# Zeroing masked exponentials of the causal diagonal tiles on POOL instead of adding mask products on PE

**Trace summary.** How to read it: one execution, slowest core, us unless ns; L and a number is a source line. 1 busy time by engine, 2 the same in 40 slices (tenths; PEclk the granted TensorE clock), 3 DMA queues, 4 the chain that set the end, 5 groups by cost and what they waited for, 6 DMA issues and landing times.

```text
span 1341.8 us, 20414 instructions
## 1 busy us (share of the span) xinstructions
PE 1155.1 (86%) x6774; PEld 612.7 (46%) x6774; DVE 1059.7 (79%) x2048; ACT 872.2 (65%) x1558; POOL 293.5 (22%) x402
## 2 busy tenths in 40 slices
PE   6598888894888986858888888889998999999997
PEld 3222232232567752311111111113777777787876
DVE  7688888846889859399899999894887787777786
ACT  6366666663312222718888888887776787887885
POOL 5445100013001010320000000221133333333323
PEclk9699999997799988959999999999998999999999
DMA  5111111102000000010101111000102212121120
GB/s 155 40 29 36 36 33 35 31 7 65 1 0 0 0 1 0 14 37 19 29 21 32 23 27 27 23 6 6 64 1 75 53 33 64 33 44 52 32 72 24
DMA packets 61377, 42.92 MB, mean 32 GB/s; under 512 B 41079, under 2 KB 50426, under 8 KB 59098
## 3 DMA queue, kind: packets, MB, share of 16 engines
q1 hardware_dynamic: 61274, 41.63, 12.5%
HBM read 23.83 MB, written 1.18 MB: 19 GB/s over the span
## 4 chain that ended last, share of the span: by engine, by line
PE 54%; DVE 19%; ACT 13%; issue 10%; DMA 1%; SPq 1%; POOL 0%; DVEq 0%; ACTq 0%; POOLq 0%
PE PS L672 15%; PE PS L646 6%; ACT PB L1214 6%; PE PS L868 5%; PE PS L1002 4%; PE PS L1004 4%; PE PS L1003 4%; PE PS L621 4%; DVE HML L1926 3%; ACT HMH L1419 2%; ACT XH L1416 2%; DVE X L1739 2%; DVE NMA L1583 2%; PE PS L860 1%; PE PS L569 1%
## 5 line engine op out<-in xcount | busy, mean ns | idle before, releaser
L1214 ACT ACTIVATE PB<-PS 128x512 f32<-128x512 f32 x476 | 258.3, 594 | 50.5 <-PE PS L646 37.7
L1926 DVE TENSOR_TENSOR HML<-XH,HMH 128x512 fp32r<-128x512 f32 x256 | 198.6, 791 | 80.6 <-ACT HMH L1419 77.9
L672 PE MATMUL PS<-PB,VA 128*32 128x512 f32 (+3 forms) x1792 | 253.2, 563 | 0.0
L1416 ACT ACTIVATE XH<-PS,B 128x512 f32<-128x512 f32 x256 | 182.5, 713 | 40.0 <-PE PS L1004 38.2
L1219 ACT ACTIVATE PB<-PS 128x1024 f32<-128x1024 f32 (+1 forms) x192 | 149.7, 813 | 86.1 <-PE PS L656 84.6
L1419 ACT ACTIVATE HMH<-PS,B 128x512 fp32r<-128x512 f32 x256 | 183.9, 718 | 0.0
L1568 DVE TENSOR_REDUCE NMA<-PS 128x2 f32<-128x1024 f32 x128 | 156.9, 1225 | 31.7 <-PE PS L615 29.4
L1568 DVE TENSOR_REDUCE NMB<-PS 128x2 f32<-128x1024 f32 x128 | 155.7, 1216 | 0.0
L2276 POOL TENSOR_TENSOR hT<-hT,HX 128x512 f32<-128x512 f32 x64 | 96.7, 1510 | 268.8 <-DVE HX L1935 268.7
L1580 DVE CUSTOM_DVE_ANT_0 HX<-PS,CAUSAL 128x128 f32<-128x128 f32 (+3 forms) x256 | 115.5, 488 | 30.5 <-PE PS L621 28.5
L646 PE MATMUL PS<-QT,KT 64*128 64x512 bf16 x476 | 94.0, 387 | 48.3 <-ACT PB L1214 48.3
(11 more groups left out here) (299 smaller groups left out, 1818.9 us busy)
## 6 DMA issues: line engine op xcount, KB each, us to landing
PB<-chosen SPq DMA_DIRECT2D x16, 1024.0 KB, 4.8
KT<-KP SPq DMA_DIRECT2D x192, 32.0 KB, 2.0
QT<-QP SPq DMA_DIRECT2D x192, 32.0 KB, 2.0
hT<-OT SPq DMA_DIRECT2D x64, 32.0 KB
X<-in_L_attn_x SPq DMA_DIRECT2D x2, 512.0 KB, 5.0
CSV<-in_rope SPq DMA_DIRECT2D x1, 1024.0 KB, 7.6
QT<-ZERO SPq DMA_DIRECT2D x32, 32.0 KB, 2.0
QT<-NMT SPq DMA_DIRECT2D x64, 6.0 KB
```

Source lines behind the costliest of these rows:

```text
L672: last = mm(PS[c0:c0 + 32, 6 + l, q0:512], VA[:, v0:v0 + 32], PB[:, 2 * (j % 2) + half, a, q0:512], start=j == 0, stop=j == (3 if l == 0 a ...
L1214: A(PB[:, 2 * (j % 2) + half, a, :], PS[:, single_at["s", n, a] % 3, :], ACT.Exp).then_inc(s["exp_done1"], 1)
L1416: A(HMF[:, f, :], PS[:, 2 + f, :], ACT.Gelu_apprx_tanh, bias=B1[:, e, f:f + 1])
L1926: V.tensor_tensor(HML[:, at, :], HMF[:, f, :], HMH[:, at, :].bitcast(F32), ALU.subtract).then_inc(s["g_lo"], 1)
```

**Starting point.**

| | before |
|---|---|
| median of 3 runs | 1343.75 us |
| profiled execution, its own time | 1343.55 us |
| span in the profile | 1341.8 us |
| PE busy | 1155.1 us, 86% |
| DVE busy | 1059.7 us, 79% |
| ACT busy | 872.2 us, 65% |
| POOL busy | 293.5 us, 22% |

**Computes.**

```python
def _L0_attn_ref(x, Wq, Wk, Wv, Wo):           # H = 16 heads, Dh = 8, S = 1024
    q, k = _rope((x @ Wq.T).reshape(B, S, H, Dh), (x @ Wk.T).reshape(B, S, H, Dh))
    v = (x @ Wv.T).reshape(B, S, H, Dh)
    scores = jnp.einsum('bqhd,bkhd->bhqk', q, k) * scale
    causal = jnp.triu(jnp.ones((S, S), dtype=bool), k=1)
    scores = jnp.where(causal, -jnp.inf, scores)
    attn = jax.nn.softmax(scores, axis=-1)
    out = jnp.einsum('bhqk,bkhd->bqhd', attn, v).reshape(B, S, H * Dh)
    return out @ Wo.T
...
h = _layernorm(x) * (1 + ca) + sa
x = x + ga * _L0_attn_ref(h, ...)              # causal attention, the stage of the change
h = _layernorm(x) * (1 + cb) + sb
x = x + gb * _L0_ffn_ref(h, ...)               # attention over heads and 8 gated experts
...                                            # second block: full attention, 4 rounds of 4 experts
```

**Change tried.** PE's four mask matmuls on each diagonal tile are left out, so that the exponential of a masked score is taken as it is (the maximum that is subtracted still leaves masked scores out). After ACT's exponential of a diagonal tile POOL sets the masked entries of PB to zero with one affine_select over 128 x (2 x 128) floats, and PE's product with the values waits for that (semaphore `first_cut`). POOL's other work of this stage is cut into pieces, each put behind one of these selects. The tile of mask constants (ISB) and 640 columns of the constant input go.

```diff
@@ def scores(u, g): @@
-                    diag = l == 0 and j >= 4 * half
                     last = [mm(PS[:, 2 * (n % 2) + a, q0:512], KT[64 * a:64 * a + 64, r, P * j:P * j + P],
-                               QT[64 * a:64 * a + 64, r, 512 * half + q0:512 * half + 512], start=True, stop=not diag) for a in range(2)]
-                    if diag:
-                        for h in range(2):
-                            last = [mm(PS[:, 2 * (n % 2) + a, q0:q0 + P], ISB[64 * a:64 * a + 64, 0, h, :],
-                                       ISB[64 * a:64 * a + 64, 2, h, :], start=False, stop=h == 1) for a in range(2)]
+                               QT[64 * a:64 * a + 64, r, 512 * half + q0:512 * half + 512], start=True, stop=True) for a in range(2)]
@@ def values(u, j): @@
                     pe.wait_ge(s[f"exp_done{l}"], exps(known) if l else known)
+                    if l == 0:
+                        pe.wait_ge(s["first_cut"], u * TB + j + 1)
@@ pool @@
-            Q.tensor_copy(IDB[:, :], IDF)
-            Q.tensor_copy(ISB[:, :, :, :].rearrange("p k h n -> p (k h n)"), CST[:, C_IS:C_IS + 6 * P]).then_inc(s["masks_ready"], 1)
+            Q.tensor_copy(IDB[:, :], IDF).then_inc(s["masks_ready"], 1)
...
-                for v in range(U):
+                def split_maxima(v):
                     pool.wait_ge(s[f"nm_ready{l}"], v + 1)
...
-                    if l == 0 and v < 2:
-                        rotated(6 + v)
-                        rest(6 + v)
-                        lowest(6 + v)
-                    if l == 0 and v == 2:
-                        spread_products()
-                    if l == 0 and v == 3:
-                        final_rows(0)
-                    if l == 0 and v == 4:
+                def cut(u, j):
+
+                    g = sched[0][0].index((j // 4, j, P * (j % 4)))
+                    pool.wait_ge(s["exp_done0"], u * len(sched[0][0]) + g + 1)
+                    tile = PB[:, 2 * (j % 2) + j // 4, :, P * (j % 4):P * (j % 4) + P]
+                    Q.affine_select(tile, tile, [[0, 2], [1, P]], ALU.is_ge, 0.0, base=0, channel_multiplier=-1).then_inc(s["first_cut"], 1)
+
+                def beside(u, j):
+
+                    n = (0, 1, None, 2, None, 3)[j] if j < 6 else None
+                    if u == 0 and j in (1, 3):
+                        (rest if j == 1 else lowest)(6)
+                    if u == 0 and 4 <= j < 7:
+                        rotated(7, (j - 4,))
...
+                    if u == 2:
+                        spread_products(n)
+                    if 3 <= u < 6 and 4 * u - 12 + n < 11:
+                        final_row(0, 4 * u - 12 + n)
...
+                    if u == 8:
+                        gated_experts(n)
+
+                if l == 0:
+                    split_maxima(0)
+                    rotated(6)
+                    for u in range(U):
+                        for j in range(TB):
+                            cut(u, j)
+                            if j == 2 and u + 1 < U:
+                                split_maxima(u + 1)
+                            beside(u, j)
+                for v in range(U if l else 0):
+                    split_maxima(v)
```

More of the change, by code:

```diff
@@ L39 @@
 BF16 = mybir.dt.bfloat16
-C_ID, C_HM, C_REP, C_TIE, C_MSK, C_BLK, C_IS, C_MQ, C_MS, C_R3, C_HC = \
-    0, 128, 144, 272, 288, 296, 424, 680, 936, 1192, 1320
-C_END = 1336
+C_ID, C_HM, C_REP, C_TIE, C_MSK, C_BLK, C_MQ, C_R3, C_HC = 0, 128, 144, 272, 288, 296, 424, 552, 680
+C_END = 696
 VPAD = 24
@@ L86, in build @@
         IDB = sb("IDB", [P, P], BF16)
-        ISB = sb("ISB", [P, 3, 2, P], BF16)
         ONES = sb("ONES", [1, P])
@@ L233, in logits_bank @@
             return {0: 6, 2: 1}.get(x, 0)
-        names = """ct_loaded keys_filled first_loaded masks_ready rows_psum small_loaded later_loaded experts_loaded weights_transposed weights_copied
+        names = """ct_loaded keys_filled first_cut first_loaded masks_ready rows_psum small_loaded later_loaded experts_loaded weights_transposed weights_copied
             rep_ready bd_ready w3_ready w3_copied wr_ready rope_loaded silu_exp silu_ready mod_ready mod_rows_copied
@@ L907, in heads @@
                 pe.wait_ge(s["later_loaded"], NLATER)
-                pe.wait_ge(s["wux_ready"], 1)
+                pe.wait_ge(s["wux_ready"], 2)
                 turn("h", 0)
@@ L2083, in _, with spread_products @@
                 last.then_inc(s["ln_xhat"], 1)
[L2085 to L2090, removed]
+            def spread_products(part):
+                if part == 0:
+                    plink(Q.memset(BD[:, :, :], 0.0))
+                    plink(Q.memset(BSX[:, :, :], 0.0))
+                    pool.wait_ge(s["weights_copied"], 3)
+                if part in (1, 2):
+                    n = part - 1
                     for m in range(2):
@@ L2097, in spread_products, with final_row @@
                                       BS5[0:1, c:c + 3].unsqueeze(1).broadcast_to([1, H, 3]))
[L2098 to L2106, removed]
+                if part == 3:
+                    Q.tensor_tensor(SVB[:, :], CST[:, C_HC:C_HC + H], SPREAD[:, 10 + HD:11 + HD].broadcast_to([P, H]), ALU.mult)
+                    Q.tensor_tensor(WQB[:, :, :], to3(CST[:, C_HC:C_HC + H], HD),
+                                    SPREAD[:, 10:10 + HD].unsqueeze(1).broadcast_to([P, H, HD]), ALU.mult).then_inc(s["bd_ready"], 1)
+            def final_row(l, n):
+                m = MODR[:, l, :, (0, 3, 2)[n // 5], :]
+                if n == 0:
+                    pool.wait_ge(s["mod_rows_copied"], l + 1)
+                if n == 10:
+                    plink(Q.tensor_scalar(m, m, 1.0, None, ALU.add))
+                    pool.sem_inc(s["rows_final"], 1)
+                elif n % 5 == 0:
                     plink(Q.tensor_scalar(SGN, m, 0.0, 2.0, ALU.is_ge, ALU.mult))
+                elif n % 5 == 1:
                     plink(Q.tensor_scalar(SGN, SGN, -1.0, None, ALU.add))
+                elif n % 5 == 3:
+                    plink(Q.tensor_scalar(m, m, 0.25, None, ALU.max))
+                else:
                     plink(Q.tensor_tensor(m, m, SGN, ALU.mult))
[L2110 to L2113, removed]
             def output_weights(l):
@@ L2118, in output_weights, with latent_ones, latent_weights, laid @@
                 last.then_inc(s["wog_ready"], 1)
-            def latent_weights():
+            def latent_ones(half):
                 pool.wait_ge(s["wog_ready"], 1)
-                plink(Q.memset(LT[L:L + 1, :], 1.0))
+                plink(Q.memset(LT[L:L + 1, S * half:S * half + S], 1.0))
+            def latent_weights(v, part):
                 pool.wait_ge(s["later_loaded"], NLATER)
[L2124 to L2128, removed]
+                def laid(ap):
+                    return ap.rearrange("p (d h) -> p h d", h=H) if v == 0 else ap.rearrange("p (h d) -> p h d", h=H)
+                up = WUB[:, P:3 * P].rearrange("p (h e) -> p h e", h=H)
+                if part == 0:
@@ L2129, in latent_weights @@
                     Q.tensor_copy(laid(WUX[:, v, 0:P]), WUB[:, 0:P].rearrange("p (h d) -> p h d", h=H))
-                    Q.tensor_copy(laid(WUX[:, v, P:2 * P]), up[:, :, 0:HD])
+                    plink(Q.tensor_copy(laid(WUX[:, v, P:2 * P]), up[:, :, 0:HD]))
+                else:
                     Q.tensor_copy(WUX[:, v, 2 * P:3 * P].rearrange("p (h d) -> p h d", h=H), up[:, :, HD:2 * HD])
                     last = Q.tensor_copy(laid(WQX[:, v, :]), FW[:, 0, :].rearrange("p (h d) -> p h d", h=H))
-                last.then_inc(s["wux_ready"], 1)
+                    last.then_inc(s["wux_ready"], 1)
+                    pool.wait_ge(s["wux_ready"], v + 1)
@@ L2134, in latent_weights, with temperature, gated_experts @@
+            def temperature():
                 Q.tensor_scalar(WT[:, 4, :], WT[:, 4, :], TEMP[:, 0:1], None, ALU.mult).then_inc(s["temp_ready"], 1)
                 Q.tensor_scalar(BCOL[:, 2:3], BCOL[:, 2:3], TEMP[:, 0:1], None, ALU.mult).then_inc(s["temp_ready"], 1)
-            def gated_experts():
+            def gated_experts(n):
+                b, e = n // 2, slice(4 * (n % 2), 4 * (n % 2) + 4)
                 pool.wait_ge(s["experts_loaded"], 16)
-                for b in range(B):
-                    last = Q.tensor_tensor(WEG[:, b, :, :], WE[:, :, :], MODR[:, 0, b, 3, :].unsqueeze(1).broadcast_to([P, E0, D]), ALU.mult)
-                last.then_inc(s["weg_ready"], 1)
+                last = Q.tensor_tensor(WEG[:, b, e, :], WE[:, e, :], MODR[:, 0, b, 3, :].unsqueeze(1).broadcast_to([P, 4, D]), ALU.mult)
+                if n == 3:
+                    last.then_inc(s["weg_ready"], 1)
@@ L2167, in lowest, with rotated @@
                     Q.tensor_tensor(part(l, i, 2), src, part(l, i, 1), ALU.subtract).then_inc(s[f"parts_ready{l}"], 1)
-                def rotated(i):
+                def rotated(i, parts=range(3)):
                     g, x = tiles[0][i]
@@ L2175, in rotated @@
```

(50 more changed lines are left out.)

**Outcome.** About level: a run takes 0.45% more time than it did.

The changed kernel takes 1348.29 us, the median of 20 runs (1340.53 to 1351.02), against 1343.7 us for the kernel before in the same session (20 runs, 1334.5 to 1344.93). The ratio is 1.0045 with a 95% interval of 1.0027 to 1.0063: slower by 3.6 to 8.5 us. Runs of one and the same kernel spread over some 11 us and go with the mean granted clock of the run (the share of full speed that PE was given): of 29 later runs of the kernel before, with a median of 1339.12 us, those near 1335 us have a granted clock of 0.954, those near 1344 us one of 0.945 to 0.947. So the cause is looked for in the stage of the change, where two traces can be laid over each other, and not in the whole time alone.

The account below looks back on a forecast made before the run. PE was taken to pace key tiles 4 to 7, waiting mostly for DVE before that. Losing 0.8 against 0.6 us gained, 0.2 us in 16 units, gave 3 us, plus 1 us side work: 1347 us, range 1329 to 1364.

Parts of the forecast that it names:

- the selects against the mask products: Attention, each of 16 units: 0.8 us lost to selects against 0.6 us gained, 0.2 us a unit, 3 us slower.
- POOL's side work: Attention, a few units: POOL's other work delays selects there and adds about 1 us in all.
- the places of the waits: Values products of key tiles 4 and 6 wait for the select, 0.35 and 0.45 us; tiles 0 to 3 hide it.
- What the mask products give: Attention's diagonal tiles: removal frees PE 1.7 us a unit, only 0.6 us shortens it; the rest becomes waits for DVE.
- What the selects cost: Between exponential and values product: a select of 0.73 to 0.85 us plus about 0.1 us handing over loses 0.8 us a unit.
- The other side: Select takes about 0.4 us, both waits vanish, up to 0.8 us a unit gained, 1331 us; faster by over 0.5%: chance 0.28.

**Why the prediction came out right, and where its terms were wrong.**

The kernel became 0.45% slower (interval 0.27 to 0.63%), 1343.7 to 1348.29 us. The prediction said 1347 us, as 3 us for the selects against the mask products and 1 us for POOL's side work. The direction and the places of the waits were right. That the total was right to about a microsecond is luck: the two terms together measured 1.7 us (1.0 and 0.7), and half or more of the 5.0 us by which the attention grew in the trace is a cause that the prediction doesn't have.

**What the mask products give.** The attention runs in 16 units; a plain unit is one in which POOL has no side work. The prediction held that of the 1.7 us of PE work in a unit only 0.6 us would shorten it, since DVE has 12.4 us of work in the unit's 15.1 us. The direction was right, the size three times too large. With mask products and selects both left out a plain unit took 14.90 us against 15.08 us: 0.18 us. DVE reduces from three banks in turn, and PE's next maxima product waits for a bank at nearly every step; a PE that is done earlier waits longer (with the change, DVE ended 32.5 us of its idle time ahead of these products in the attention, against 26.0 us before). Of the 0.18 us, 0.11 us came from the one step behind the values product of key tile 4 (1.42 to 1.31 us), which PE sets, and 0.05 us from the step after it.

**What the selects cost.** The prediction took a select as 0.73 to 0.85 us, from POOL operations of another kind on 256 columns, with 0.1 us of handing over, and the loss as 0.8 us in a unit. The select took 0.41 us and the handing over 0.2 us, 0.62 us in all from the exponential's end to the start of the values product. Put in beside the mask products it cost 0.29 us a unit (15.37 against 15.08 us), without them 0.24 us (15.14 against 14.90). The places were right: only ahead of the values products of key tiles 4 and 6. There the product had started 0.51 and 0.44 us behind the exponential before, and the prediction's own sum with 0.62 us gives 0.11 + 0.18 = 0.29 us, as measured. With each select done twice, 0.48 us longer, the unit grew by 0.96 us, twice that. Both terms were too large, and their difference, predicted as 0.2 us in a unit, was 0.06 us, about 1 us over 16 units.

**The other side.** The prediction's way to a faster kernel was a select of about 0.4 us, with which both waits would vanish and 0.8 us a unit be gained, 1331 us. The select did take 0.41 us, and the kernel was slower all the same. The condition came true and the conclusion failed: with both hand-overs it is 0.62 us, more than the 0.51 and 0.44 us that were free, and there were never 0.8 us to gain, only 0.18 us.

**POOL's side work.** The prediction gave it 1 us. Over the 15.14 us of a plain unit, units 3, 4, 6 and 7 took 0.06 to 0.13 us more, unit 8 0.29 us more. In unit 8 a 1.27 us product of POOL (201.37 to 202.64 us) stands ahead of the select of key tile 6, and the values product starts 0.78 us behind the maxima's product instead of 0.50 us. Together that is 0.7 us against the predicted 1 us. Unit 0, where POOL has side products too, took 0.4 us more than before (17.05 against 16.67 us); with neither mask products nor selects it took 16.00 us, so there the mask products were worth 0.7 us and the selects with POOL's side work cost 1.05 us.

**What was missing.** The main part of the measured loss in the trace is none of these: the last unit took 15.94 us instead of 13.10 us, 2.8 of the attention's 5.0 us. PE had half clock (1.2 GHz) from 296 to 303 us, inside that unit. The kernel before has full clock from 72 us, in its first unit, to 310.8 us, behind its attention. A second trace of the changed kernel showed the same, 15.99 us, a second one of the kernel before again 13.10 us, and with the last two units put back as before the unit took 13.10 us at full clock and the attention was 3.1 us shorter. With every select done twice the last unit took 13.40 us at full clock. With one select it should take no more, so half clock accounts for at least 2.5 us; this is worked out, as no trace has the changed kernel's last unit at full clock. The rest of its loss, and the 0.37 us of unit 14 (14.95 against 14.58 us), go with a stretch in which DVE has no maxima left to reduce (in the window from 289 to 296 us it was idle), so that the selects stand open; they were not measured by themselves. The Trainium skill (TensorE: Matmul & The Clock Gate, Part 1) says that a block sets PE's clock by how busy PE has been recently, and names two states, 1.2 and 2.4 GHz; the traces agree on the two states, with stretches at a granted clock of 1.0 and 0.5 and none between. That the half clock comes early with the change and not without is what these four traces and the one with the last two units as before show; by which property of the change is open, since with twice the selects PE was idle for longer (busy 4.73 to 5.63 us of 7, against 5.71 and 6.73 us before the fall) and kept its clock.

So the main cause of the measured loss: of the 5.0 us by which the attention grew, 2.5 us or more are 7 us of half clock in its last unit. The rest is that the gain that was there to have was 0.18 us in a unit, because DVE sets the pace, and the selects' 0.24 us, with 0.7 us for POOL's side work, more than used it up. The 0.9 us by which the changed kernel's trace is behind at the first exponential is not steady: in the second traces it is 0.2 us ahead (65.0 against 65.2 us). Open is whether the early half clock comes in every run of the changed kernel: 4 of its 20 runs took 1340.5 to 1342.5 us, at a granted clock of 0.949 to 0.950, and no trace of such a run was taken. Its lowest time is 6.0 us above the lowest of the kernel before (1340.53 against 1334.5) and its highest 6.1 us above the highest (1351.02 against 1344.93), which points to a loss in all its runs but doesn't show it. Open is also how much of the whole difference is the run's granted clock outside the attention, which moves a run by more than the change does: at a clock of 0.945 the changed kernel took 1348.1 us on average (8 runs) against 1345.1 us for 5 later runs of the kernel before, 3.0 us more, and the early half clock itself lowers that mean clock.

**What to carry to other kernels.**

Before taking work from the busiest engine, look at what its next instruction waits for at each step: here PE was busy 87% of the stage and yet of the twelve steps of a unit one gave 0.11 us, the next 0.05 us and the others almost nothing. A task moved to an idle engine is free only as far as its duration with both hand-overs fits into the time between producer and consumer: here 0.62 us against 0.51 and 0.44 us cost 0.29 us in a unit, and what came on top of that, 0.48 us at each of two places, counted in full. Doubling the task shows in one run at how many places it stands open. Count a stage's last unit apart from the others: its limits differ, and the clock may too. And where runs of one kernel fall into groups by granted clock, compare runs with the same one: the kernel with neither mask products nor selects had the same median as the kernel before within 0.3%, and was 4 us faster at either clock.

**What the hardware showed that was not expected.**

POOL's affine_select on 128 x 256 floats in place takes 0.41 us; it starts 0.07 us after ACT's end, and PE's weight load starts 0.11 us after its end.

A small operation of DVE with two inputs in SBUF can be held up by one of POOL. With the selects doubled, DVE's 128x8 combination, 0.17 us at the median of 14, once took 0.66 us, and ended 0.03 us after POOL's product. Two lines of that timeline:

```profile
202.07 1.27 POOL L2149 TENSOR_TENSOR WEG<-WE,MODR 128x512 f32<-128x512 f32 x1
...
202.71 0.66 DVE L1585 TENSOR_TENSOR NM<-NMA,NMB 128x8 f32<-128x8 f32 x1
```

The Trainium skill (SBUF — State Buffer, SBUF: two separate sides) describes a port pair that DVE and GpSimd share and that a DVE operation with two inputs in SBUF, or one of GpSimd, holds for a whole instruction, the other blocking; this line agrees with it. DVE's operation on a diagonal tile, with its scores in PSUM, was not slowed by the selects: it took 285 to 693 ns before and after.

Runs of one kernel differ by some 11 us with the granted clock. Part of that lies behind the attention: there the trace of the kernel with neither mask products nor selects, a run of 1335.65 us, took 1031.4 us, and that of the kernel before, a run of 1343.55 us, 1036.4 us. So a change of 0.3% in one stage is better read from the stage in the trace than from the whole time.
